# Converting weight units over four passes, gating by Silu only in slots without a conversion, and a reordered first stage

## What was changed

- 36 units are converted in the first stage. The other 60 are converted anew from the codes in each pass up to one of their own (`store_pass`: 0, 1, 2, 3 or 2, in turn), stored in that pass, and loaded as bfloat16 after it. Passes 0 to 3 have 60, 48, 36 and 12 conversions, with 12, 12, 24 and 12 stores (in the kernel before 55, 0, 0, 0, each with a store).
- A gate uses Silu where the slot has no conversion (20, 29, 37 and 55 of the 64 gates in passes 0 to 3), else Tanh with `gated`. The plan of the pairs knows this.
- In the first stage the first two channel blocks are projected tile by tile together, the first four chunks side by side as the columns of `u` come in; ScalarE's and VectorE's order follows. Six weight buffers are loaded before the later tiles of `u` (three of them in ring buffers).
- At the start of pass 0 the first three units run side by side, block by block as `x1n` is written, over six PSUM banks; in pass 0 the gate and up matmuls rotate over three pairs of banks instead of two. Two decays and the first drive are made before the slots begin.

```diff
@@ -26,9 +26,17 @@
 
 NU = IC + 2 * EC
 R = 5
-FLY = [u for u in range(NU) if u < 88 and u * 5 % 8 < 5]
+FLY = [u for u in range(NU) if u < 88 and u * 11 % 16 < 11]
 EARLY = [u for u in range(NU) if u not in FLY]
 NP = len(EARLY)
+
+
+def store_pass(u):
+
+    if u not in FLY:
+        return -1
+    return (0, 1, 2, 3, 2)[FLY.index(u) % 5]
...
+def is_conv(z):
+
+    return z < NP or (z - NP) // NU <= store_pass((z - NP) % NU)
+
+
+def is_stored(z):
+    return z < NP or (z - NP) // NU == store_pass((z - NP) % NU)
+
+
+CONVS = [z for z in range(NP + NT * NU) if is_conv(z)]
+
+
+def by_silu(t, ic):
+
+
+    return not is_conv(NP + t * NU + ic + 3)
+
+
+TANH = [(t, ic) for t in range(NT) for ic in range(IC) if not by_silu(t, ic)]
+
+
+def m_n(t, ic):
+
+    return TANH.index((t, ic)) + 1
+
+
 def conv_n(z):
 
-    return z + 1 if z < NP else NP + FLY.index(z - NP) + 1
-
-
-def is_conv(z):
-    return z < NP or (z - NP) in FLY
+    return CONVS.index(z) + 1
 
 
 def stored_n(z):
 
+    return 16 * sum(1 for y in range(z % R, z + 1, R) if is_stored(y))
+
+
+def cast_n(z):
+
     return 16 * sum(1 for y in range(z % R, z + 1, R) if is_conv(y))
-
-
-def cast_n(z):
...
-        c = 0.36 if t == 0 else 0.19
+        c = 0.19 if by_silu(t, s - 1) else 0.36
...
+        def gu_bank(t, ic):
+
+
+            m = (ic + 1) % 3 if t == 0 else ic % 2
+            return psP[2 * m], psP[2 * m + 1]
...
+        ORDER = [(ec, i) for ec in (0, 1) for i in range(5)]
+        ORDER += [(ec, 3 * j + t) for t in (5, 6) for ec in (0, 1) for j in range(3)]
+        ORDER += [(0, 7), (0, 10), (0, 13), (2, 0), (2, 1), (1, 7), (1, 10), (1, 13)]
+        for ec in range(2, EC):
+            if ec == 2:
+                ORDER += [(2, 2), (2, 3), (2, 4)]
+            ORDER += [(ec, i) for i in range(5, 12)]
+            if ec + 1 < EC:
+                ORDER += [(ec + 1, 0), (ec + 1, 1)]
+            ORDER += [(ec, 12), (ec, 13)]
+            if ec + 1 < EC:
+                ORDER += [(ec + 1, 2), (ec + 1, 3), (ec + 1, 4)]
+        POS = {c: k for k, c in enumerate(ORDER)}
...
+        WSLOT = [0, 1, 2, 4, 5, 6] + [(y - 3) % 4 for y in range(6, 3 * EC)]
+        wst_b = [wst[:, k * 2048:(k + 1) * 2048] for k in range(4)]
+        wst_b += [ring[:, 4 * 4096:4 * 4096 + 2048], ring[:, 4 * 4096 + 2048:5 * 4096],
+                  ring[:, 3 * 4096:3 * 4096 + 2048]]
...
                     if z - R >= NP:
                         sy.wait_ge(s_pe, q - R + 1)
-                    if q < 2 * NU:
-                        e = NP + u if u in FLY else EARLY.index(u)
+                    if u not in FLY and q < NU:
+                        e = EARLY.index(u)
+                        sy.wait_ge(s_st[e % R], stored_n(e))
+                    elif q // NU == store_pass(u) + 1:
+                        e = NP + store_pass(u) * NU + u
                         sy.wait_ge(s_st[e % R], stored_n(e))
...
-                    while z < NP * y // (3 * EC):
+                    while z < NP * (y - 6) // (3 * EC - 6):
+                        if z == 3:
+                            gp.wait_ge(s_prj, chunk_n(1, NCH - 1))
...
-                        if t == 0 and s + 4 in FLY:
-                            load_conv(NP + s + 4)
+                        if t * NU + s + 4 < NT * NU and is_conv(NP + t * NU + s + 4):
+                            load_conv(NP + t * NU + s + 4)
...
+                for k in range(EC):
+                    if k % 4 == 0:
+                        te.wait_ge(s_ub0[k // 4], 16)
+                    for idx in range(4):
+                        j, c, w = CH[idx]
+                        if k == 0 and idx % 2 == 0:
+                            te.wait_ge(s_wst[WSLOT[j]], wst_n(j))
+                        mm = te.matmul(psP[idx][:, 0:w], wst_w(j, k), u3[:, k, c:c + w],
+                                       start=(k == 0), stop=(k == EC - 1))
+                        if k == EC - 1:
+                            mm.then_inc(s_prj, 1)
+                for g, (ec, idx) in enumerate(ORDER):
+                    if g < 4:
+                        continue
+                    j, c, w = CH[idx]
+                    y = ec * 3 + j
...
+                te.wait_ge(s_bst, 3 * EC)
+                te.wait_ge(s_cst, 3 * EC)
+                for q in range(3):
+                    unit_ready(q)
+                for k in range(EC):
+                    te.wait_ge(s_x1c, k + 1)
+                    for s in range(3):
+                        bG, bU = gu_bank(0, s)
+                        mg = te.matmul(bG[:], gate_w(NP + s, 0, k), x1n3[:, k, :],
+                                       start=(k == 0), stop=(k == EC - 1))
+                        mu = te.matmul(bU[:], gate_w(NP + s, 1, k), x1n3[:, k, :],
+                                       start=(k == 0), stop=(k == EC - 1))
...
-                        if t == 0 and s + 1 in FLY:
-                            store_unit(NP + s + 1)
-                        if t == 0 and s + 2 in FLY:
-                            subtract(NP + s + 2)
+                        if q + 1 < NT * NU and is_stored(NP + q + 1):
+                            store_unit(NP + q + 1)
+                        if 0 < q < NT * NU - 2 and is_conv(NP + q + 2):
+                            subtract(NP + q + 2)
...
-                    if t == 0:
-                        se.activation(out=th3[:, ic % 2, :], in_=psF[2 * (ic % 2)][:],
+                    if not by_silu(t, ic):
+                        se.activation(out=th3[:, ic % 2, :], in_=gu_bank(t, ic)[0][:],
                                       func=AF.Tanh, scale=gsh_v[:, ic:ic + 1]
...
                 gather0(EC - 1, N - 1)
                 sums(0, EC - 1)
+                ve.memset(wp3[:, :, T:T + 1], 1.0)
+                v = v_done(ve.memset(wp3[:, :, T + 1:T + 2], 0.0))
                 variance(0, psQ, var1, s_stat1, s_msq1, s_var1)
+                ve.wait_ge(s_vself, v)
                 for ec in range(EC):
                     x1_block(0, ec)
+                drive(1, 0)
+                drive_u(1, 0)
...
-                        if t == 0 and 1 <= s <= IC:
+                        if 1 <= s <= IC and not by_silu(t, s - 1):
                             gated(t, s - 1)
```

More of the change, by code:

```diff
@@ L239, in build @@
         s_ubt = [sem(f"s_ubt{i}") for i in range(3)]
-        s_wst = [sem(f"s_wst{i}") for i in range(4)]
+        s_wst = [sem(f"s_wst{i}") for i in range(7)]
         s_u0 = [sem(f"s_u0{i}") for i in range(2)]
@@ L293, in build, with bank, wst_before, wst_n @@
         LAST_OF = [7, 10, 13]
-        def chunk_n(ec, idx):
-            return ec * NCH + idx + 1
+        ORDER = [(ec, i) for ec in (0, 1) for i in range(5)]
[11 more added lines that the diff above has]
+        POS = {c: k for k, c in enumerate(ORDER)}
+        def chunk_n(ec, idx):
+            return POS[ec, idx] + 1
+        def bank(ec, idx):
+            return psP[POS[ec, idx] % 6]
+        WSLOT = [0, 1, 2, 4, 5, 6] + [(y - 3) % 4 for y in range(6, 3 * EC)]
+        wst_b = [wst[:, k * 2048:(k + 1) * 2048] for k in range(4)]
+        wst_b += [ring[:, 4 * 4096:4 * 4096 + 2048], ring[:, 4 * 4096 + 2048:5 * 4096],
+                  ring[:, 3 * 4096:3 * 4096 + 2048]]
+        def wst_before(y):
+            return max((x for x in range(y) if WSLOT[x] == WSLOT[y]), default=None)
+        def wst_n(y):
+            return 16 * WSLOT[:y + 1].count(WSLOT[y])
+        def wst_w(y, k):
+            return wst_b[WSLOT[y]][:, k * 128:(k + 1) * 128]
+        def L_N(ec, i):
+            if ec == 0:
+                return (1, 3, 5, 7)[i]
+            if ec == 1:
+                return (2, 4, 6, 9)[i]
+            return 8 if ec == 2 and i == 0 else 4 * ec + 1 + i
+        def DT_N(ec, i):
+            if ec == 0:
+                return (2, 5, 7, 9)[i]
+            if ec == 1:
+                return (4, 6, 8, 12)[i]
+            return 11 if ec == 2 and i == 0 else 5 * ec + 2 + i
+        def BC_N(ec, t):
+            return 2 * t - 1 + ec if ec < 2 else 3 * ec + t
         def item(ec, j, t):
-            return ec * 9 + j * 3 + t - 1
+            return (t - 1) * 6 + ec * 3 + j if ec < 2 else ec * 9 + j * 3 + t - 1
         def nrm1(t, ec):
@@ L340, in _ @@
                 load_u0(1)
-                for ec in range(EC):
-                    if ec >= 1 and ec + 1 < EC:
+                for t in (1, 2, 3):
+                    for ec in (0, 1):
+                        for j in range(3):
+                            spill(ec, j, t)
+                            if t == 2 and ec == 0 and j == 0:
+                                load_u0(2)
+                for ec in range(2, EC):
+                    if ec + 1 < EC:
                         load_u0(ec + 1)
@@ L362, in _ @@
                 for q in range(NT * NU):
-                    if q not in FLY:
+                    if not is_conv(NP + q):
                         load_unit(q)
@@ L567, in bank_free @@
                     elif idx < 8:
```

(106 more changed lines are left out.)

154 lines of the change are left out of this document (92 added, 62 removed).

## What the kernel has to compute

```python
dt = softplus(u @ Wdt + bdt) + 1e-4;  b = u @ Wb + bb;  c = u @ Wc + bc
# per channel d and state n (16 of them), along the sequence
x[n] = exp(dt * A[n]) * x[n] + dt * b * B_base[n] * u
y    = sum_n(c * C_base[n] * x[n]) + D * u
x1   = layernorm(u + y)
g = x1 @ Wg.T;  p = x1 @ Wu.T          # W = (int32 code - 128) * row scale
x2   = layernorm(x1 + (silu(g) * p) @ Wd.T)
```

## The kernel as it stood

| what | value |
|---|---|
| median of 3 runs | 3908.34 us (3781.97 to 4218.48) |
| the profiled execution's own time | 3783.79 us |
| its span | 3782.2 us |
| busy in the span | PE 91%, DVE 75%, ACT 52%, POOL 7% |
| first stage (0 to 905 us), waits of DVE for ACT's decays | 103.5 us in 36 waits |
| pass 2 (2454 to 3118 us), busy | PE 655.95, DVE 568.09, ACT 386.15, DMA share 0.61 |
| pass 3 (3118 to 3782 us), busy | PE 620.42, DVE 110.89, ACT 53.66, DMA share 0.44 |
| ring<-wc loads | 329 of 1024 KB, 5.5 us from issue to landing |
| ring<-wq casting loads | 96 of 1024 KB, 16.8 us |
| wc<-ring stores | 96 of 1024 KB, 13.0 us |

### One profiled run, no edit

How to read it: one execution, slowest core, us unless ns; L and a number is a source line. 1 busy time by engine, 2 the same in 40 slices (tenths; PEclk the granted TensorE clock), 3 DMA queues, 4 the chain that set the end, 5 groups by cost and what they waited for, 6 DMA issues and landing times.

```text
span 3782.2 us, 48698 instructions; the slowest of 8 cores (3736.6 to 3782.2 us)
## 1 busy us (share of the span) xinstructions
PE 3446.8 (91%) x15589; PEld 1564.7 (41%) x15904; DVE 2834.7 (75%) x3299; ACT 1982.9 (52%) x2615; POOL 261.9 (7%) x487
## 2 busy tenths in 40 slices
PE   4998989984888988789999999999999999999995
PEld 1444444441333333334444444344444444444442
DVE  1988899988999999769999998899999742111113
ACT  2866677775666665446787733578884220110000
POOL 1000000000000000021000001110000121000000
PEclk8999999996999999999999999999999999999997
DMA  9988888788999999887655567765546676444442
GB/s 165 216 195 202 194 205 206 190 203 252 243 240 245 253 239 256 223 301 240 201 195 177 195 208 256 249 239 181 194 177 219 216 266 217 154 156 149 165 175 78
DMA packets 177550, 788.05 MB, mean 208 GB/s; under 512 B 20368, under 2 KB 28560, under 8 KB 110608
## 3 DMA queue, kind: packets, MB, share of 16 engines
q1 hardware_dynamic: 70560, 389.55, 30.5%
q0 software_dynamic: 56816, 227.57, 29.2%
q10 hardware_dynamic: 49920, 167.79, 12.3%
HBM read 718.77 MB, written 201.33 MB: 243 GB/s over the span
## 4 chain that ended last, share of the span: by engine, by line
PE 35%; DVE 23%; DMA 18%; issue 16%; ACT 4%; ACTq 1%; DVEq 1%; POOL 1%; another core or an unknown queue 0%; POOLq 0%; SPq 0%
PE psF L667 16%; DVE abw L1111 10%; PE psF L643 7%; PE psF L651 7%; DMA r2f<-x2r 5%; DVE ya_t L1131 3%; PE psF L588 3%; DMA dbc<-nrm 3%; DMA ring<-wq 3%; DMA dbc<-stg 2%; DMA wc<-ring 2%; DVE xp_t L1074 1%; DMA u_bf<-u 1%; ACT ab_t L760 1%; DVE ya_t L1138 1%
## 5 line engine op out<-in xcount | busy, mean ns | idle before, releaser
L643 PE MATMUL psF<-x1n,ring 128*128 128x512 bf16 x4013 | 932.8, 383 | 66.8 <-ACT x1n L845 35.7
L651 PE MATMUL psF<-x1n,ring 128*128 128x512 bf16 x4015 | 923.1, 380 | 47.4 <-DVE h_t L1247 42.8
L667 PE MATMUL psF<-h_t,ring 128*128 128x512 bf16 x4014 | 894.6, 383 | 45.5 <-ACT ring L743 35.5
L1111 DVE TENSOR_TENSOR_SCAN abw<-abw,cpk_t,wp 128x1026 f32<-128x1026 f32 x384 | 901.6, 2348 | 33.9 <-ACT abw L779 26.6
L643 PEld LDWEIGHTS psF<-x1n,ring 128*128 128x128 bf16 x4096 | 401.7, 99 | 564.6 <-issue 96.7
L667 PEld LDWEIGHTS psF<-h_t,ring 128*128 128x128 bf16 x4096 | 402.9, 99 | 537.5 <-issue 65.7
L651 PEld LDWEIGHTS psF<-x1n,ring 128*128 128x128 bf16 x4096 | 397.9, 98 | 540.1 <-issue 71.5
L588 PE MATMUL psF<-u_bf,wst 128*128 128x512 bf16 (+1 forms) x2346 | 505.1, 373 | 86.2 <-DVE dt L1012 31.1
L1074 DVE TENSOR_TENSOR_SCAN xp_t<-ab_t,w 128x768 f32<-128x768 f32 x256 | 448.1, 1751 | 107.2 <-ACT ab_t L760 103.5
L743 ACT ACTIVATE ring<-ring,cv_t 128x4096 bf16<-128x4096 bf16 x96 | 355.3, 3701 | 153.1 <-DMA ring<-wq 153.0
L1247 DVE SCALAR_TENSOR_TENSOR h_t<-psF,cpk_t,th 128x512 bf16<-128x512 f32 x192 | 143.4, 747 | 369.0 <-PE psF L651 369.0
(11 more groups left out here) (143 smaller groups left out, 1942.6 us busy)
## 6 DMA issues: line engine op xcount, KB each, us to landing
ring<-wc SPq DMA_DIRECT2D x329, 1024.0 KB, 5.5
ring<-wq POOLq DMA_DIRECT2D x96, 1024.0 KB, 16.8
wc<-ring ACTq DMA_DIRECT2D x96, 1024.0 KB, 13.0
wst<-wmix POOLq DMA_DIRECT2D x48, 512.0 KB, 12.1
dtc<-dbc ACTq DMA_DIRECT2D x48, 512.0 KB, 6.7
dbc<-stg SPq DMA_DIRECT2D x84, 256.0 KB, 18.5
rsp<-r_t ACTq DMA_DIRECT2D x64, 256.0 KB, 5.7
x2r<-x1f POOLq DMA_DIRECT2D x64, 256.0 KB, 5.3
```

The source lines that it names most:

```text
L643: mm = te.matmul(bG[:], gate_w(NP + q, 0, k), x1n3[:, k, :], start=(k == 0), stop=(k == EC - 1))
L651: mm = te.matmul(bU[:], gate_w(NP + q, 1, k), x1n3[:, k, :], start=(k == 0), stop=(k == EC - 1))
L667: mm = te.matmul(psF[hc % 4][:], down_w(NP + q, k), h3[:, kk, :], start=(kk == 0), stop=(kk == IC - 1))
L1111: ve.tensor_tensor_scan(out=abp[:, P % 4, :], data0=abp[:, P % 4, :], data1=wp3[:, ec % 2, :], initial=crr3[:, ec * NM + m, 0:1], op0=ALU. ...
```

## Timing with the edit

Change in run time: -1.4%.

The changed kernel took 3726.35 us (median of 4 runs, 3719.7 to 4030.88), the kernel before 3845.15 us (median of 4 runs, 3774.99 to 4218.48). The ratio is 0.9856, with a 95% interval of 0.9808 to 0.9904: 1.4% faster.

A forecast was written before the change was run, and what follows sets the result against it. It took TensorE to bound pass 1, DMA load to hold pass 0 before the change and VectorE after it. The sum was 3782 - 50 (first stage) - 85 (pass 0) + 30 (passes 1 to 3), about 3677 us, range 3600 to 3790.

The forecast's parts named there:

- First stage and pass 0: Before pass 1: earlier scans, fewer conversions and slacker spills give -50 us; fewer stores in pass 0 give -85 us.
- some 30 us from idle time: First stage: five conversions fewer and slacker spills take perhaps 30 us from its 162 us of idle time.
- The reason given for pass 0: Pass 0: 60 casting loads with only 12 stores need some 110 us less DMA time, near 715 us.
- its floor: Pass 0: VectorE bounds it at 768 us, 782 less 20 gated operations of 0.68 us; pass takes 800 instead of 885.
- The step that failed: Passes 1 and 2: added conversions, gated operations and DMA share 0.93 cost 20 us in pass 1, 10 in pass 2.
- The length of 664 us: Pass 1: length used for the kernel before, with TensorE busy 648 us and VectorE 630 of it.
- The table loads: Pass 1: 35 x 2 table loads of 1.28 us saved on ScalarE, against 178 us of added conversions.
- The way to the other side: Passes 1 and 2: casting loads saturate DMA, TensorE waits for units, each 100 us longer, 3847 us; slower by over 2%: 0.09.

## Looking back

### Why the prediction was right in sign and too large

The measured 3726 us (ratio 0.9856) lie in the range of 3600 to 3790, but the forecast of 3677 was a gain of 2.8%, and it was 1.4%. The main cause: the conversions and gated operations moved into passes 1 and 2 cost 88 us there (1364 us before, 1452 after) and not the 30 forecast, and ate most of the 143 us won in the first stage and pass 0. The terms of the sum:

- **First stage and pass 0, forecast -50 and -85, together -135; measured -101 and -42, together -143.** That the two together came out near is luck: the first won twice its forecast, the second half. Partly the border moved, as the new start of pass 0 begins while its input is still being written. In the first stage VectorE's wait for ScalarE's decays fell from 103.5 to 11.6 us, where the forecast took some 30 us from idle time, and the granted clock rose from 0.93 to 0.98, with TensorE busy 17 us less. Of the 143 us, the new order of the first stage and of the start brings 24: with the old split of 41 and 55 units put back and the new order kept, the two stages took 1660 us (on another chip, where the spans have it at 28), against 1684 before and 1541 with the change. The other 119 come from the plan of conversions, with the Silu gates that it lets into pass 0 (these were worth about 13).
- **The reason given for pass 0 was right, its floor wasn't.** The forecast said that the stores and casting loads on the DMA engines hold the pass, and that 12 stores instead of 55 free it. With all units converted and stored in pass 0, the pass took 864 us at a DMA share of 0.97; with 12 stores and the same 60 casting loads it took 748 at 0.86. The stores cost not by DMA time alone: the queue of the casting loads waited 475.6 us for stores to land before it could refill a buffer, and 45.8 us with 12 of them. The forecast then had VectorE bound the pass at 768 us and the pass at 800. That floor was read from a stretch that ended 87 us late: by the true borders VectorE had 695 us of work in a pass of 791, not 782 in 885, and after the change 702 in 751 (one core of each kernel).
- **The step that failed: passes 1 and 2, forecast +20 and +10; measured +48 and +40.** The forecast named the burden (178 us more of ScalarE, 24 us more of VectorE, a DMA share of 0.93, which was not worked out) and priced it as if free room on each engine were enough. The stage had no such room: by its true borders pass 1 had TensorE busy 670 and VectorE 652 of 687 us. VectorE's added work and added idle time both came out as length: over the two passes 38 us more work and 48 us more idle time on the cores read. Of the 88 us TensorE spent 69 idle and 19 in matmuls that took longer, at a granted clock of 0.98 against 0.99 and 1.00. The length of 664 us used in the forecast was a third of what follows 1790 us, itself 87 us late, not a measured pass.
- **Which part of the burden counts.** With plain bfloat16 loads in place of the casting ones and ScalarE's work kept, the two passes took 1410 us instead of 1452, so the casting loads make 42 of the 88 us, the largest part. That run also put these loads on another queue and halved what they read from HBM; which of the queue, the reading and the conversion of the type counts isn't shown. Leaving out the gated operations made them 26 us shorter. Leaving out ScalarE's 3.7 us conversions, 167 us of work in pass 1 alone, made them 5 us shorter, which is within the spread of the cores. Measured from the other end: with no conversions in these passes but the mixed gates kept they took 1397 us, 33 more than before. The parts need not add up exactly, and about 15 us are assigned to none of them. The DMA share itself was forecast too high (0.93, measured 0.86), and yet the cost was forecast too low. What the traces show is not saturation but many transfers taking longer; by which chain of waits that reaches TensorE isn't shown. In pass 1 the load of 512 KB that feeds the scans went from 6.0 to 13.6 us, the plain weight load from 5.9 to 8.4, and with plain loads in place of the casting ones they took 6.5 and 5.6.
- **The table loads.** The forecast credited ScalarE with 35 x 2 loads saved in pass 1, and counted it as room only. It was needed: with the conversions kept and Silu for all gates of passes 1 to 3, passes 1 and 2 rose to 756 and 735 us and TensorE waited 38 us for ScalarE in pass 1. The Trainium skill (ScalarE: Activation LUTs, What ACT_TABLE_LOAD costs) gives about 1283 ns for a load and about 1380 ns of drain behind it, 2.66 us for a switch. The trace has the 1283, but nothing of a drain: in pass 1 ScalarE's next operation began right behind each load. The page's section on table sets puts Tanh into the set of Exp. By that rule a Tanh gate between decays needs no load, and the trace agrees but for one: in pass 1 the 35 Tanh gates had one load, at the first of them, the 29 Silu gates 29, with 29 more for the Exp behind them.
- **The way to the other side** (casting loads saturate the DMA engines, each pass 100 us longer, 3847 us) named the right place and cause, the casting loads, but not how they cost: the DMA share was 0.86, TensorE never waited for a weight unit in passes 1 and 2, and the passes grew by 48 and 40 us.

### What to carry to other kernels

When work is moved from a stage held by transfers into a stage that is full on two compute engines, the idle share left on each engine is no price. Here each operation added to the fuller engine and the idle time that slower transfers gave it both came out as length. Casting loads that are repeated in later passes can be cheaper than converting each unit once with its store, because the store holds the buffer: here 48 stores cost 116 us in the stage where they were dense, and doing without them cost 55 elsewhere. And find the true borders of the stages in the timeline, on all cores, before a length enters a sum.

### What the runs showed of the hardware

- A 1 MB load that casts from int32 to bfloat16 costs the DMA engines about 3.2 us more of busy time than a plain 1 MB bfloat16 load (155 us of share for 48 of them). It reads twice as much from HBM: 814.19 MB in all against 713.53 with 96 of these loads made plain.
- 167 us of ScalarE's work in one pass, in pieces of 3.7 us between other work, could be left out for 5 us in two passes, while 62 operations of 0.68 us on VectorE (42 us) were worth 26.
- The same first stage took between 787 and 848 us on different cores and runs, 61 us apart, so spans of single executions can't resolve effects of 20 us here.
- With 60 stores instead of 12 in a pass of 60 casting loads, the queue of the loads waited 475.6 us for stores to land, against 45.8, and the pass took 864 us instead of 748.
